# Last layer of a four-layer convolution stack: the depthwise taps as 32x32 tiles of TensorE, the 8x8 transforms as 64-row tiles

## The diff under test

All nine taps go to TensorE, for the whole strip at a time. For each of three channel blocks of 128 (`ct`) and each tap, sixteen products run over tiles of 32 rows by 32 columns of the array: four groups of 32 channels (`g`, rows) by four pairs of image rows (`j`, columns). Their sums over nine taps lie in `ps_conv`, where channel group g has bank g and row pair j has partitions 32j to 32j+31. The channel order is such that groups 0 and 1 of a block are GELU arguments and groups 2 and 3 the values they gate, and ScalarE and VectorE read both straight from PSUM into `gated`. The VectorE passes over taps, the copies to `acc` and the copies of `ps_wide` go; `scale` now reads the widened values from PSUM. Widening uses 64-row tiles (two halves of the strip beside each other, no zero padding), the forward and inverse transforms 64x64 tiles, and the output product 32-row by 64-column tiles. Of PSUM, `ps_conv` holds four banks and is shared by the taps of three blocks and the output; `ps_x` and `ps_y` hold two banks each and serve all other stages in turn. The lists of all engines are in a new order, with the taps of a block cut in three groups of three. Beginning a strip is now three steps ahead of its taps and finishing its grid two. The residual tiles hold even and odd rows on separate halves of the partitions. The other three layers are untouched.

In the excerpt, "..." marks what is left out: the old functions (shown above), loads and stores, `halo_copies` and `normalise` (much as before), and loop control.

```diff
@@ -1216,180 +1216,171 @@
...
+    PX = PATCH * PATCH
+    NJ = 4
-    TAPS = [(0, 0), (0, 2), (2, 0), (2, 2), (0, 1), (2, 1), (1, 0), (1, 2), (1, 1)]
-    UNITS = [(0, 0), (0, 1), (0, 2), (1, 2), (1, 0), (1, 1)]
-    NPE = 3
+    TAPS = 9
+    NX = 2
-        x_res = [s.sbuf(f"x_res{i}", [P, PATCH, HW_]) for i in range(2)]
+        x_res = [s.sbuf(f"x_res{i}", [P, PATCH // 2, W]) for i in range(NX)]
-        turned = s.sbuf("turned", [P, BJ, P])
-        spectrum = s.sbuf("spectrum", [P, BJ, P])
-        wide = s.sbuf("wide", [P, 2, BJ, CIN])
-        acc = [[s.sbuf(f"acc{r}{c}", [P, RU, W]) for c in range(CTS)] for r in range(2)]
-        gated = [s.sbuf(f"gated{r}", [P, RU, W]) for r in range(2)]
+        turned = s.sbuf("turned", [P, NJ, P])
+        spectrum = [s.sbuf(f"spectrum{k}", [P, NJ, 2, PX]) for k in range(2)]
+        wide = [s.sbuf(f"wide{k}", [P, 2, NJ, CIN]) for k in range(2)]
+        gated = [s.sbuf(f"gated{t}", [P, 2, 2, W]) for t in range(CTS)]
-        to_freq = s.sbuf("to_freq", [P, P])
-        to_pixel = s.sbuf("to_pixel", [P, P])
+        ident32 = s.sbuf("ident32", [P, 32])
+        to_freq = s.sbuf("to_freq", [P, PX])
+        to_pixel = s.sbuf("to_pixel", [P, PX])
-        w_in_s = s.sbuf("w_in", [P, 2, CIN])
-        diag = s.sbuf("diag", [P, CTS, NPE, P])
-        w_out_s = s.sbuf("w_out", [P, 2, C])
+        w_in_s = s.sbuf("w_in", [P, CIN])
+        diag = s.sbuf("diag", [P, CTS, TAPS, 32])
+        w_out_s = s.sbuf("w_out", [P, 2 * CTS, C])
...
-        ps_turn = s.psum("ps_turn", [P, BJ, P])
-        ps_out = s.psum("ps_out", [P, RU, HW_])
-        ps_wide = [s.psum(f"ps_wide{i}", [P, BANK]) for i in range(2)]
-        ps_grid = [s.psum(f"ps_grid{i}", [P, BJ, PATCH, 2 * PATCH]) for i in range(2)]
-        ps_taps = s.psum("ps_taps", [P, RU, W])
+        ps_x = s.psum("ps_x", [P, 2, BANK])
+        ps_y = s.psum("ps_y", [P, 2, BANK])
+        ps_conv = s.psum("ps_conv", [P, 4, 2, W])
...
+            step(None, None, (0, 0, 0))
+            step(None, (0, 0, 0), (0, 1, 1))
+            step(None, (0, 1, 1), (0, 2, 2))
...
+                        step((b, q, i), ahead(q, i, 2), ahead(q, i, 3))
...
+            def go():
+                nc.tensor.sem_inc(may_multiply, 1)
+            def turn(m, k):
+                for j in range(NJ):
+                    last = nc.tensor.matmul(ps_x[:, 0, j * P:(j + 1) * P],
+                                            normed[:, (k * NJ + j) * 2:(k * NJ + j) * 2 + 2, :, :
+                                                   ].rearrange("p a r c -> p (a r c)"),
+                                            ident[:, :], start=True, stop=True, is_transpose=True)
+                last.then_inc(turned_done, 1)
+            def transform(k):
+                for j in range(NJ):
+                    for p in range(2):
+                        for f in range(2):
+                            last = nc.tensor.matmul(ps_x[f * C:(f + 1) * C, p, j * PX:(j + 1) * PX],
+                                                    turned[p * PX:(p + 1) * PX, j, f * C:(f + 1) * C],
+                                                    to_freq[p * PX:(p + 1) * PX, :], start=True, stop=True)
+                            if j == NJ - 1:
+                                last.then_inc(spectrum_done, 1)
+            def project(ps, k, j):
+                for f in range(2):
+                    nc.tensor.matmul(ps[:, f, 0:CIN],
+                                     spectrum[k][f * C:(f + 1) * C, j, :, :].rearrange("p a b -> p (a b)"),
+                                     w_in_s[f * C:(f + 1) * C, :], start=True, stop=True).then_inc(wide_done, 1)
+            def invert(ps, k, ct):
+                for f in range(2):
+                    for j in range(NJ):
+                        at = (f * NJ + j) * PX
+                        for p in range(2):
+                            for h in range(2):
+                                last = nc.tensor.matmul(
+                                    ps[h * C:(h + 1) * C, p, at:at + PX],
+                                    wide[k][p * PX:(p + 1) * PX, f, j, ct * P + h * C:ct * P + (h + 1) * C],
+                                    to_pixel[p * PX:(p + 1) * PX, :], start=True, stop=True)
+                                if f == 1 and j == NJ - 1:
+                                    last.then_inc(grid_done, 1)
+            def taps(i, ct, group):
+                for t in range(3 * group, 3 * group + 3):
+                    kh, kw = divmod(t, 3)
+                    for j in range(4):
+                        for g in range(4):
+                            gp, jp = slice(32 * g, 32 * g + 32), slice(32 * j, 32 * j + 32)
+                            last = nc.tensor.matmul(ps_conv[jp, g, :, :], diag[gp, ct, t, :],
+                                                    grid[i][gp, ct, 2 * j + kh:2 * j + kh + 2, kw:kw + W],
+                                                    start=(t == 0), stop=(t == TAPS - 1))
+                            if t == TAPS - 1:
+                                last.then_inc(conv_done, 1)
+            def output():
+                for a in range(2 * CTS):
+                    for e in range(2):
+                        for j in range(4):
+                            jp = slice(32 * j, 32 * j + 32)
+                            last = nc.tensor.matmul(ps_conv[e * C:(e + 1) * C, j, 0, :], w_out_s[jp, a, :],
+                                                    gated[a // 2][jp, a % 2, e, :],
+                                                    start=(a == 0), stop=(a == 2 * CTS - 1))
+                            if a == 2 * CTS - 1:
+                                last.then_inc(out_done, 1)
+            def step(conv, made, begun):
+                if conv:
+                    q, ci = number(conv), conv[2]
+                if made:
+                    n = number(made)
+                if begun:
+                    m = number(begun)
+                if made:
+                    pe.wait_ge(wide_ready, n * WIDES + NJ)
+                    go()
+                    invert(ps_x, 0, 0)
+                    invert(ps_y, 0, 1)
+                if conv:
+                    pe.wait_ge(y_ready, q)
+                    pe.wait_ge(halo_ready, q + (1 if edge(conv, S - 1) else 2))
+                    go()
+                    taps(ci, 0, 0)
+                if begun:
+                    pe.wait_ge(normed_ready, m + 1)
+                    if made:
+                        pe.wait_ge(grid_ready, n * GRIDS + 1)
+                    go()
+                    turn(m, 0)
+                if conv:
+                    taps(ci, 0, 1)
+                if begun:
+                    pe.wait_ge(turned_ready, m * SPECTRA + 1)
+                    go()
+                    transform(0)
+                if conv:
+                    taps(ci, 0, 2)
+                if made:
+                    pe.wait_ge(grid_ready, n * GRIDS + 2)
+                    go()
+                    invert(ps_y, 0, 2)
+                    if begun:
+                        pe.wait_ge(spectrum_ready, m * SPECTRA + 1)
+                    else:
+                        pe.wait_ge(grid_ready, n * GRIDS + 1)
+                    go()
+                    project(ps_x, 1, 0)
+                    pe.wait_ge(grid_ready, n * GRIDS + 3)
+                    go()
+                    project(ps_y, 1, 1)
+                if conv:
+                    pe.wait_ge(gate_ready, q * CTS + 1)
+                    go()
+                    taps(ci, 1, 0)
+                if made:
+                    pe.wait_ge(wide_ready, n * WIDES + NJ + 1)
+                    go()
+                    project(ps_x, 1, 2)
+                if conv:
+                    taps(ci, 1, 1)
+                if made:
+                    pe.wait_ge(wide_ready, n * WIDES + NJ + 2)
+                    go()
+                    project(ps_y, 1, 3)
+                if conv:
+                    taps(ci, 1, 2)
+                if begun:
+                    if made:
+                        pe.wait_ge(wide_ready, n * WIDES + NJ + 3)
+                    else:
+                        pe.wait_ge(spectrum_ready, m * SPECTRA + 1)
+                    go()
+                    turn(m, 1)
+                if made:
+                    pe.wait_ge(wide_ready, n * WIDES + 2 * NJ)
+                    go()
+                    invert(ps_y, 1, 0)
+                if begun:
+                    pe.wait_ge(turned_ready, m * SPECTRA + 2)
+                    go()
+                    transform(1)
+                if conv:
+                    pe.wait_ge(gate_ready, q * CTS + 2)
+                    go()
+                    taps(ci, 2, 0)
+                if begun:
+                    pe.wait_ge(spectrum_ready, m * SPECTRA + 2)
+                    go()
+                    project(ps_x, 0, 0)
+                if conv:
+                    taps(ci, 2, 1)
+                if made:
```

(192 more changed lines are left out.)

414 lines of the change are left out of this document (85 added, 329 removed).

## The program it belongs to

```python
# group norm first; 64 channels are widened to 384
x = einsum('bchw,oc->bohw', x, w_in)               # w_in: (384, 64)
xp = x in patches of 8x8 pixels
xf = rfft2(xp) * fft_filter                        # a gain per channel and frequency
x  = irfft2(xf), back in place
x  = depthwise 3x3 convolution(x, w_dw), padding 1 # 384 channels
x1, x2 = split(x, 2, axis=1)                       # 192 channels each
x  = gelu(x1, approximate=False) * x2
y  = einsum('bchw,oc->bohw', x, w_out)             # w_out: (64, 192)
# out = layer input + y
```

## Baseline

| | before |
|---|---|
| median time of 3 runs | 24023.33 us (24018.34 to 24030.14) |
| span of the profiled execution | 24022.5 us |
| TensorE products, busy | 22695.5 us (94%), 84506 instructions |
| TensorE weight loads, busy | 12363.8 us (51%), 84506 instructions |
| VectorE busy | 19950.8 us (83%), 18716 instructions |
| ScalarE busy | 10011.1 us (42%), 13744 instructions |
| GpSimd busy | 655.2 us (3%) |
| granted TensorE clock, 9000 to 24022 us | 0.99 of full speed |
| share of the DMA engines, 9000 to 24022 us | 0.12 |
| TensorE / VectorE / ScalarE busy, 9000 to 24022 us | 14639.55 / 14165.07 / 7087.40 us of 15022 |

### One profiled run, no edit

The page is one execution under the profiler, slowest core; times in us unless marked ns, Lnnn a source line. Parts: engine busy times, 40 slices in busy tenths (PEclk is TensorE's granted clock), DMA queues, the critical chain, the costliest instruction groups (busy, mean ns, idle before and its releaser), DMA issues.

```text
span 24022.5 us, 257185 instructions
## 1 busy us (share of the span) xinstructions
PE 22695.5 (94%) x84506; PEld 12363.8 (51%) x84506; DVE 19950.8 (83%) x18716; ACT 10011.1 (42%) x13744; POOL 655.2 (3%) x1054
## 2 busy tenths in 40 slices
PE   9887888899999899999999999999999999999998
PEld 9643333344444455555555555555555555555554
DVE  5584444577777699999999999999999999999999
ACT  1111111355545444444444444444444444444443
POOL 0010000111111000000000000000000000000000
PEclk9998888999999999999999999999999999999999
DMA  6897676422322111111111111111111111111111
GB/s 210 211 328 115 120 122 120 91 83 77 84 83 77 47 27 27 25 27 27 27 25 26 27 27 25 26 27 27 25 27 27 25 27 27 27 25 27 27 25 23
DMA packets 1665587, 1472.95 MB, mean 61 GB/s; under 512 B 147861, under 2 KB 1602021, under 8 KB 1653733
## 3 DMA queue, kind: packets, MB, share of 16 engines
q1 hardware_dynamic: 1586020, 1294.01, 23.2%
q0 software_dynamic: 78080, 160.87, 2.4%
HBM read 891.12 MB, written 541.08 MB: 60 GB/s over the span
## 4 chain that ended last, share of the span: by engine, by line
PE 60%; issue 4%; ACT 2%; DVE 1%; ACTq 0%; SPq 0%; DMA 0%; POOL 0%; POOLq 0%
PE l_ps_taps L1620 33%; PE l_ps_grid L1607 12%; PE l_ps_wide L1597 8%; PE l_ps_out L1632 2%; PE l_ps_turn L1588 2%; PE l_ps_out L1633 2%; ACT l_wide L1453 2%; PE l_ps_turn L1580 1%; DVE l_acc L1714 1%; ACT l_acc L1469 0%; ACTq L1452 0%; DVE l_acc L1732 0%; DVE l_gated L1735 0%; SPq L1351 0%; DVE l_x_res L1744 0%
## 5 line engine op out<-in xcount | busy, mean ns | idle before, releaser
L1714 DVE SCALAR_TENSOR_TENSOR l_acc<-l_grid,l_w_dw,l_acc 128x1024 f32<-128x1024 f32 x9216 | 11789.8, 1283 | 842.0 <-ACT l_acc L1469 612.6
L1620 PE MATMUL l_ps_taps<-l_grid,l_diag 128*128 128x512 f32 x18432 | 8249.6, 597 | 213.5 <-issue 189.0
L1620 PEld LDWEIGHTS l_ps_taps<-l_grid,l_diag 128*128 128x128 f32 x18432 | 3412.8, 191 | 4048.8 <-issue 3962.3
L1469 ACT ACTIVATE l_acc<-l_ps_taps 128x1024 f32<-128x1024 f32 x1536 | 1573.0, 1024 | 5519.2 <-PE l_ps_taps L1620 5519.1
L1081 PE MATMUL dw_ps<-dw_padded,dw_band 128*128 128x512 f32 x7168 | 3186.8, 595 | 97.0 <-DMA dw_edge<-dw_padded 40.6
L1597 PE MATMUL l_ps_wide<-l_w_in,l_spectrum 128*128 128x384 f32 x8192 | 3094.7, 503 | 161.2 <-ACT l_wide L1453 157.5
L1607 PEld LDWEIGHTS l_ps_grid<-l_to_pixel,l_wide 128*128 128x128 f32 x24576 | 2934.2, 191 | 402.9 <-issue 327.8
L1607 PE MATMUL l_ps_grid<-l_to_pixel,l_wide 128*128 128x128 f32 x24576 | 3011.9, 279 | 0.8 <-ACT l_grid L1482 0.8
L837 PE MATMUL dil_ps<-dil_normed,dil_taps 128*128 128x512 f32 (+1 forms) x4608 | 2074.5, 612 | 575.9 <-ACT dil_normed L814 575.9
L1453 ACT ACTIVATE l_wide<-l_ps_wide 128x384 f32<-128x384 f32 x4096 | 1924.1, 491 | 1192.4 <-PE l_ps_wide L1597 1192.0
L1597 PEld LDWEIGHTS l_ps_wide<-l_w_in,l_spectrum 128*128 128x128 f32 x8192 | 1427.8, 189 | 1910.1 <-ACT l_wide L1453 862.3
(11 more groups left out here) (130 smaller groups left out, 15858.1 us busy)
## 6 DMA issues: line engine op xcount, KB each, us to landing
fwd_x<-in_x SPq DMA_DIRECT2D x128, 1024.0 KB, 7.7
inv_x<-in_x SPq DMA_DIRECT2D x128, 1024.0 KB, 13.8
x<-inv_x POOLq DMA_DIRECT2D x128, 1024.0 KB, 9.2
dw_x<-x SPq DMA_DIRECT2D x128, 1024.0 KB, 11.7
x<-dw_x SPq DMA_DIRECT2D x128, 1024.0 KB, 6.3
l_x_in<-x SPq DMA_DIRECT2D x512, 256.0 KB, 4.4
l_x_res<-x SPq DMA_DIRECT2D x512, 256.0 KB, 3.9
out_y<-l_x_res SPq DMA_DIRECT2D x512, 256.0 KB, 3.4
```

Source lines behind the costliest of these rows:

```text
L1469: nc.scalar.activation(acc[r][ct][:, :, :], ps_taps[:, :, :], ACT.Copy).then_inc(taps_copied, 1)
L1620: last = nc.tensor.matmul(ps_taps[:, 2 * h:2 * h + 2, :], diag[:, ct, m, :], grid[ci][:, ct, r0:r0 + 2, kw:kw + W], start=(m == 0), stop=( ...
L1714: nc.vector.scalar_tensor_tensor(acc[r][ct][:, :, :], src, w, acc[r][ct][:, :, :], ALU.mult, ALU.add).then_inc(chain if t < NCHAIN else un ...
```

## Measured

Faster: a run takes 8.3% less time than it did.

The changed kernel takes 22046.24 us (median of 4 runs, 22029.88 to 22074.64); the kernel before, timed with it, 24026.74 us. The ratio is 0.9175, with an interval of 0.9162 to 0.9188: 1,980 us or 8.2% less. The profiled execution has a span of 22028.2 us.

A forecast was written before the change was run, and what follows sets the result against it. TensorE's stream was taken to bound the last layer: stage terms sum to 52 us a strip, 53 with bare waits, against 60.7; over 256 strips about 2.0 ms saved, giving 22,000 us, range 20,500 to 24,700.

The forecast's parts named there:

- Both must shrink; VectorE no longer bounds, TensorE's stream decides.: Last layer: TensorE and VectorE must both shrink; VectorE keeps roughly 13 us a strip, so TensorE's stream sets the time.
- Taps fall from 31 to 27 us a strip.: TensorE taps: 864 instructions on 32x32 tiles, sixteen streaming together, 54 rounds of 0.43 us, 23 us, 27 with weight loads.
- the prediction's allowance of 4 us for 54 sets: TensorE taps: weight loads raise the 23 us of 54 rounds of sixteen tiles to 27 us a strip.
- Inverse transforms 12 us, bound by their weight loads.: TensorE inverse transforms: 384 quarter-tile instructions need half of 11 us four at once; weight loads probably bind, so 12 us.
- The prediction's way to a slower kernel: TensorE: small loads and products cost about 50 ns in sequence, 1,450 pairs 73 us a strip, about 27,200 us; slower 0.22.
- Widening, output, transposes.: TensorE's other stages a strip: widening from 12 to 6 us, output near 3.5, transposes and forward transforms near 3.5.
- Bare waits, for which 1 us was added: TensorE: a few waits on copies of 0.6 us each and tile-shape changes, partly in the allowances, raise 52 us to 53.

## Looking back

### Why the prediction was right, and where it was so by luck

**Main cause.** The kernel got 1,980 us shorter because TensorE, which bounds the last layer, does the widening and the inverse transforms on tiles that work beside each other in its array, and because VectorE, a second bound close behind, lost its taps. Shown: with these two stages put back on full tiles, everything else left as changed, the kernel takes 23,530 us, so three quarters of the gain are theirs. And in the kernel before, with half of its widening columns and of their ScalarE copies left out and the taps still on VectorE, only 599 us were gained, 2.3 of the 5.0 us a strip that the products lost, with VectorE then busy 98% of the time. So moving the taps with these two stages on full tiles gives some 500 us, and a cheaper widening without moving the taps 599; the whole change gives 1,980. Of the 500 us, 1.6 us a strip are in the steady strips, mostly in the output products (3.7 us before, 2.8 after) and the taps (30.9, 30.0), which were not tested apart.

**"Both must shrink; VectorE no longer bounds, TensorE's stream decides."** Right. In the changed kernel VectorE is busy 1,392 us and ScalarE 1,720 us of 6,000 in mid-layer, TensorE 5,610.

**"Taps fall from 31 to 27 us a strip."** Too low by 3: they take 30.0 us at their undisturbed pace, and 31.3 on average. Sixteen 32x32 tiles do overlap: sixteen instructions of 512 columns take 0.555 us where one on the full array takes 0.43, so 12.4 times the rate. They do not quite reach sixteen, for a fixed 0.13 us a set, which the prediction's allowance of 4 us for 54 sets made 0.07 us. Shown by halving the columns of eight taps of nine: a set then takes 0.342 us, half the stream plus the same 0.13. What the fixed part is was not separated. The Trainium skill (TensorE: Matmul & The Clock Gate, Part 3) gives 10.6 times for sixteen such tiles against the same work in sequence; the trace agrees in kind and shows a higher rate in a long float32 stream. So moving the six taps to TensorE gained next to nothing there (30.9 before); it freed VectorE.

**"Inverse transforms 12 us, bound by their weight loads."** This was the term most wrong: they take 6.4 us. Four tiles at once would need half of the 11 us of before, the prediction said, and it doubled that for weight loads without a row that shows the cost; the half, 5.5 us, was the nearer value. 64 products on 64x64 tiles, each with its load, take 1.0 to 1.1 us, 17 ns each, against 115 ns for one of twice the columns on the full array; so loads of small tiles overlap too. The prediction's way to a slower kernel, 50 ns for each small load and product in sequence, also had no row behind it and fails by the same number.

**Widening, output, transposes.** 6, 3.5 and 3.5 us forecast; 6.6, 2.8 and 2.4 measured. Bare waits, for which 1 us was added: 2.0 us in the strip read and 2.3 on average, mostly widening products that wait 0.7 to 0.8 us for a grid copy. By the code two buffers now serve every stage but the taps and the output; that this causes the waits was not tested.

**What the sum left out.** The products and waits make 50.2 us, yet an average strip takes 54.3. Of the 4.1 us between, the turn of the loop (a gap of 3.1 to 3.6 us once in four strips, and slower groups after it) is a part that the kernel before also had; it also makes its strip 61.6 us, not the 60.7 of the stretch that was read. The rest is new: short gaps in which TensorE waits for nothing that the trace shows, and groups that run longer than their pace. With only the inverse transforms on full tiles (576 instructions a strip fewer) the short gaps before tap and inverse groups went from 99 to 4, the taps from 31.3 to 30.1 us a strip, and the kernel grew by 560 us where its products alone grew by some 1,300.

What fits is that TensorE at times has no instruction. The changed kernel gives it 2,896 a strip. With eight of nine taps at 256 columns in place of 512 the kernel took 20,868 us, and with them at 64 columns 21,110 us: taking away three quarters of the columns that these taps had left gained nothing, and 17 to 18 ns an instruction stands in both, though the granted clock was lower in the second (0.85 against 0.98). The changed kernel runs at 54.3 us / 2,896 = 18.8 ns. An average near 17 ns is not what makes it stall, though: with only the widening on full tiles a strip has as many instructions in 58.2 us, 20.1 ns each, and the short gaps are 116 in place of 99. They went away with the inverse transforms' small tiles, which pass at 17 ns for two instructions.

That the limit is the supply of instructions, rather than TensorE's work on them, is an inference. It rests on these groups, which run at twice the long-run rate for a microsecond and have gaps and slow tap groups behind them, and on the instruction queue, which moved 50.81 MB against 11.80 before (a second one 1.88 against 6.28), in packets of 16 KB. The Trainium skill (Runtime: NRT & Kernel Launch, Instruction fetch mechanics) says that each engine's instruction memory is refilled in 16 KiB blocks; 50.81 MB in 3101 packets agrees. No run here tells what sets the rate.

**So the total was right through errors that cancelled, and that was luck**: the products came out 3.8 us below their terms (48.2 against 52), while the bare waits took 1 us more than was added for them and 4.1 us of loop turns and stalls had no term of their own; on the other side the strip before was 0.9 us longer than the stretch read. The saving per strip was 7.3 us against 7.7 forecast; the other 0.1 ms of the 1,980 us lies outside the steady strips and was not traced.

### What to carry to other kernels

Sum each engine by stage before moving work between them: here the work that moved (taps) was neutral on the engine that received it, and the gain came from the stages that had been padded to full tiles, which paid in full only once the other engine was out of the way. Small products that use a quarter of TensorE's array or less are worth packing, but count instructions as well as columns: with the taps' columns cut, some 2,900 instructions a strip passed no faster than 17 ns each, and in the changed kernel nearly half of what the tiled inverse transforms saved in products was lost in short gaps and slowed groups. Read the length of a step over whole loop rounds, not from one stretch between loop edges.

### What the runs showed of the hardware that had not been expected

- Sixteen 32x32 tiles, four columns in each of four row groups and each with its own moving data, overlap: sixteen float32 products of 512 columns take 0.555 us, a single one on the full array 0.43.
- A set of sixteen 32x32 tiles costs its columns plus a fixed 0.13 us: 0.555 us at 512 columns, 0.342 at 256. With 64 columns a full group of 96 took 1.10 us, 0.18 for sixteen, by the same sum.
- In these runs TensorE got through no more than about one instruction in 17 ns over long stretches (29,180 products with their loads a millisecond), although 64 products with their loads pass in 1.0 to 1.1 us when they are at hand.
- In the run with 64-column taps TensorE was idle a quarter of the time and the granted clock averaged 0.85 of full speed, between its levels of 1.2 and 2.4 GHz; idle for 15% of the time, in the run with 256 columns, it averaged 0.98. Each was a single run.
- The turn of a loop leaves TensorE idle for 2.8 to 4.1 us, in every kernel here, and groups behind it run slower: in the changed kernel the first inverse group behind one takes 1.73 us where others take 1.0 to 1.1.
